# Batch 1's x is loaded ahead of the down weights, and batch 0's x ahead of the vectors, in a decoder layer on one core

### What does this kernel compute?

```python
# x = x + attn(layernorm(x)):  shift mix by one token, then k, v, r
k = xk @ Wk.T; v = xv @ Wv.T; r = sigmoid(xr @ Wr.T)
wkv = scan over tokens of (e1*aa + e2*v) / (e1*bb + e2)      # per channel
attn = (r * layernorm_affine(wkv)) @ Wo.T
# x = x + the same kind of scan, keys layernorm(x), values the context
# x = x + ffn(layernorm(x)):
h = silu(x @ gate.T * gate_s) * (x @ up.T * up_s)            # 1408 wide
ffn = (h @ down.T) * down_s
```

### Which lines change?

SP issues both halves of batch 0's x before `vecs`. The copy of the down weights becomes a step, `copy2`, at the head of SP's list and so at the same place as before; batch 1's two x loads now stand between `words1` and `words2`. All lists but that of POOL are laid out anew (POOL's swaps two neighbouring steps in batches 1 and 3). A step `warm` is defined and stands in no list. The work itself is the same.

```diff
     PE_STEPS = steps("""
-        turn1.0 k0.0 k1.0 v0.0 v1.0 k2.0 k3.0 v2.0 v3.0 r0.0 r1.0 r2.0 r3.0 turn2.0 turn1.1 k0.1
-        return2.0 k1.1 v0.1 v1.1 wo.0 turn3.0 r0.1 r1.1 r2.1 r3.1 k2.1 k3.1 v2.1 v3.1 y.0 flag.0
+        turn1.0 k0.0 k1.0 v0.0 v1.0 k2.0 k3.0 r0.0 r1.0 v2.0 v3.0 r2.0 r3.0 turn2.0 turn1.1 k0.1 k1.1
+        v0.1 return2.0 v1.1 wo.0 turn3.0 r0.1 r1.1 r2.1 k2.1 v2.1 k3.1 v3.1 r3.1 flag.0 y.0 turn4_0.0
...
     DVE_STEPS = steps("""
         stat1_0.0 stat1_1.0 norm0.0 norm1.0 mixk0.0 mixk1.0 mixk2.0 mixk3.0 mixv0.0 mixv1.0 mixv2.0
-        front0.0 mixv3.0 mixr0.0 front1.0 nv0.0 den0.0 num0.0 mixr1.0 part0.0 nv1.0 den1.0 num1.0 fin0.0
-        part1.0 front2.0 mixr2.0 fin1.0 mixr3.0 front3.0 nv2.0 den2.0 num2.0 nv3.0 part2.0 den3.0 num3.0
-        part3.0 fin2.0 fin3.0 stat2_0.0 stat2_1.0 stat1_0.1 stat1_1.1 norm2.0 norm3.0 norm0.1 norm1.1
+        mixv3.0 mixr0.0 front0.0 front1.0 mixr1.0 den0.0 nv0.0 mixr2.0 num0.0 nv1.0 part0.0 den1.0
+        num1.0 part1.0 fin0.0 mixr3.0 fin1.0 front2.0 front3.0 den2.0 nv2.0 num2.0 part2.0 nv3.0 den3.0
+        num3.0 part3.0 fin2.0 fin3.0 stat2_0.0 stat2_1.0 stat1_0.1 stat1_1.1 norm2.0 norm3.0 norm0.1
...
     SP_STEPS = steps("""
-        words1.0 words2.0 xload0.1 xload1.1 ctx2.0 ctx3.0 ctx0.1 ctx1.1 rload0.1 rload1.1 xload0.2
-        xload1.2 xload0.3 ctx2.1 ctx3.1 ctx0.2 out0.0 out1.0 xload1.3 rload0.2 out2.0 rload1.2 out3.0
+        copy2.0 words1.0 xload0.1 xload1.1 words2.0 ctx2.0 ctx3.0 rload0.1 xload0.2 xload1.2 ctx0.1
+        ctx1.1 rload1.1 ctx2.1 ctx3.1 ctx0.2 ctx1.2 out0.0 out1.0 xload0.3 out2.0 xload1.3 rload0.2
...
         @block.sync
         def _(sp):
-            sp.dma_start(vecs[:, :, :], vecs_in.rearrange("p (n c) -> p n c", c=C)).then_inc(vec_in, 16)
...
             load_x(0, 0)
             load_x(0, 1)
+            sp.dma_start(vecs[:, :, :], vecs_in.rearrange("p (n c) -> p n c", c=C)).then_inc(vec_in, 16)
...
             load_words(*ffn_w[0])
-            copy_words(*ffn_w[2])
...
+                elif s == "copy2":
+                    copy_words(*ffn_w[2])
```

More of the change, by code:

```diff
@@ L70, in decoder_layer @@
     PE_STEPS = steps("""
-        turn1.0 k0.0 k1.0 v0.0 v1.0 k2.0 k3.0 v2.0 v3.0 r0.0 r1.0 r2.0 r3.0 turn2.0 turn1.1 k0.1
-        return2.0 k1.1 v0.1 v1.1 wo.0 turn3.0 r0.1 r1.1 r2.1 r3.1 k2.1 k3.1 v2.1 v3.1 y.0 flag.0
-        turn4_0.0 turn4_1.0 up0.0 up1.0 turn2.1 up2.0 up3.0 up4.0 down0.0 return2.1 up5.0 down1.0 up6.0
-        turn1.2 up7.0 wo.1 k0.2 k1.2 v0.2 k2.2 k3.2 up8.0 up9.0 v1.2 v2.2 up10.0 down2.0 up11.0 down3.0
-        down4.0 down5.0 v3.2 down6.0 down7.0 down8.0 down9.0 up12.0 up13.0 turn3.1 up14.0 down10.0
@@ new lines, in decoder_layer @@
+        v0.1 return2.0 v1.1 wo.0 turn3.0 r0.1 r1.1 r2.1 k2.1 v2.1 k3.1 v3.1 r3.1 flag.0 y.0 turn4_0.0
+        turn4_1.0 up0.0 turn2.1 up1.0 up2.0 up3.0 return2.1 up4.0 up5.0 turn1.2 up6.0 wo.1 k0.2 k1.2
+        v0.2 k2.2 v1.2 k3.2 up7.0 down0.0 down1.0 down2.0 down3.0 up8.0 up9.0 v2.2 v3.2 up10.0 up11.0
+        down4.0 down5.0 down6.0 down7.0 turn3.1 up12.0 up13.0 down8.0 down9.0 down10.0 r0.2 up14.0
+        up15.0 up16.0 up17.0 down11.0 up18.0 r1.2 down12.0 down13.0 up19.0 down14.0 up20.0 up21.0
@@ new lines, in decoder_layer @@
+        down15.0 down16.0 down17.0 r2.2 down18.0 down19.0 down20.0 down21.0 y.1 r3.2 turn4_0.1 turn4_1.1
+        up0.1 turn2.2 up1.1 up2.1 up3.1 return2.2 up4.1 down0.1 down1.1 turn1.3 up5.1 wo.2 k0.3 k1.3
+        v0.3 v1.3 k2.3 k3.3 up6.1 up7.1 down2.1 v2.3 v3.3 down3.1 down4.1 up8.1 up9.1 turn3.2 down5.1
+        up10.1 up11.1 down6.1 down7.1 up12.1 up13.1 down8.1 down9.1 down10.1 up14.1 up15.1 r0.3 up16.1
+        up17.1 down11.1 r1.3 r2.3 r3.3 down12.1 up18.1 up19.1 down13.1 down14.1 down15.1 y.2 up20.1
@@ new lines, in decoder_layer @@
+        down16.1 down17.1 up21.1 down18.1 turn4_0.2 down19.1 down20.1 down21.1 up0.2 up1.2 up2.2 up3.2
+        turn4_1.2 up4.2 turn2.3 up5.2 up6.2 down0.2 down1.2 return2.3 up7.2 wo.3 up8.2 up9.2 turn3.3
+        down2.2 down3.2 up10.2 down4.2 down5.2 up11.2 down6.2 down7.2 up12.2 up13.2 down8.2 down9.2
+        down10.2 up14.2 up15.2 up16.2 up17.2 down11.2 down12.2 down13.2 up18.2 down14.2 down15.2 up19.2
+        up20.2 y.3 up21.2 down16.2 down17.2 down18.2 down19.2 turn4_0.3 down20.2 down21.2 up0.3 up1.3
@@ L91, in decoder_layer @@
+        up2.3 up3.3 up4.3 up5.3 up6.3 up7.3 down0.3 down1.3 down2.3 down3.3 down4.3 up8.3 up9.3
+        turn4_1.3 down5.3 up10.3 up11.3 up12.3 down6.3 down7.3 down8.3 down9.3 down10.3 up13.3 up14.3
+        up15.3 up16.3 up17.3 up18.3 down11.3 down12.3 down13.3 down14.3 down15.3 up19.3 up20.3 up21.3
+        down16.3 down17.3 down18.3 down19.3 down20.3 down21.3
         """)
@@ L94, in decoder_layer @@
         norm0.0 norm1.0 share_k0.0 share_k1.0 share_k2.0 share_k3.0 share_v0.0 share_v1.0 share_v2.0
[L95 to L123, removed]
@@ L124, in decoder_layer @@
-        high3.3 silu8.3 silu9.3 silu10.3 silu11.3 high4.3 silu12.3 high5.3 silu13.3 high6.3 silu14.3
-        silu15.3 silu16.3 high7.3 silu17.3 high8.3 silu18.3 silu19.3 silu20.3 high9.3 silu21.3 high10.3
+        share_v3.0 share_r0.0 share_r1.0 share_r2.0 share_r3.0 front0.0 front1.0 part0.0 part1.0
+        front2.0 tanh0.0 tanh1.0 front3.0 part2.0 tanh2.0 part3.0 tanh3.0 weigh0.0 norm2.0 norm3.0
+        norm0.1 norm1.1 weigh1.0 share_k0.1 share_k1.1 share_k2.1 share_k3.1 share_v0.1 share_v1.1
@@ new lines, in decoder_layer @@
+        share_v2.1 share_v3.1 front0.1 front1.1 share_r0.1 share_r1.1 rw0.0 part0.1 rw1.0 rw2.0 rw3.0
+        weigh2.0 weigh3.0 weigh4.0 share_r2.1 share_r3.1 part1.1 sq4.0 sq5.0 norm4.0 norm5.0 xfront0.0
+        xfront1.0 xpart0.0 weigh5.0 xpart1.0 xfront2.0 tanh0.1 xfront3.0 tanh1.1 tanh2.1 xpart2.0
+        xpart3.0 front2.1 front3.1 tanh3.1 part2.1 sq6.0 sq7.0 norm6.0 norm7.0 z4_0_0.0 z4_0_1.0
+        z4_1_0.0 z4_1_1.0 part3.1 silu0.0 silu1.0 high0.0 silu2.0 norm2.1 norm3.1 silu3.0 rw0.1 rw1.1
@@ new lines, in decoder_layer @@
+        norm0.2 rw2.1 rw3.1 norm1.2 silu4.0 high1.0 silu5.0 share_k0.2 share_k1.2 share_k2.2 share_k3.2
+        share_v0.2 silu6.0 share_v1.2 share_v2.2 share_v3.2 sq4.1 norm4.1 sq5.1 norm5.1 front0.2
+        front1.2 part0.2 share_r0.2 share_r1.2 silu7.0 part1.2 high2.0 high3.0 share_r2.2 front2.2
+        silu8.0 silu9.0 front3.2 share_r3.2 silu10.0 silu11.0 part2.2 part3.2 high4.0 high5.0 silu12.0
+        silu13.0 high6.0 xfront0.1 xfront1.1 silu14.0 silu15.0 tanh0.2 silu16.0 silu17.0 xpart0.1
@@ new lines, in decoder_layer @@
+        xpart1.1 xfront2.1 high7.0 silu18.0 high8.0 silu19.0 xfront3.1 silu20.0 silu21.0 xpart2.1
+        high9.0 high10.0 tanh1.2 xpart3.1 tanh2.2 sq6.1 sq7.1 tanh3.2 norm6.1 norm7.1 z4_0_0.1 z4_0_1.1
+        z4_1_0.1 z4_1_1.1 silu0.1 silu1.1 high0.1 norm2.2 norm3.2 silu2.1 silu3.1 rw0.2 rw1.2 rw2.2
+        rw3.2 norm0.3 silu4.1 norm1.3 share_k0.3 share_k1.3 share_k2.3 high1.1 share_k3.3 share_v0.3
+        share_v1.3 share_v2.3 share_v3.3 silu5.1 sq4.2 sq5.2 front0.3 front1.3 high2.1 norm4.2 norm5.2
@@ new lines, in decoder_layer @@
+        part0.3 share_r0.3 share_r1.3 part1.3 share_r2.3 share_r3.3 silu6.1 silu7.1 front2.3 front3.3
+        high3.1 silu8.1 silu9.1 part2.3 high4.1 silu10.1 silu11.1 part3.3 high5.1 silu12.1 silu13.1
+        xfront0.2 xfront1.2 silu14.1 high6.1 xpart0.2 silu15.1 high7.1 silu16.1 silu17.1 xfront2.2
+        xpart1.2 tanh0.3 tanh1.3 tanh2.3 xfront3.2 tanh3.3 xpart2.2 xpart3.2 high8.1 silu18.1 silu19.1
+        high9.1 silu20.1 sq6.2 norm6.2 silu21.1 high10.1 z4_0_0.2 z4_0_1.2 silu0.2 silu1.2 sq7.2 high0.2
@@ new lines, in decoder_layer @@
+        silu2.2 norm7.2 z4_1_0.2 z4_1_1.2 silu3.2 high1.2 silu4.2 norm2.3 norm3.3 silu5.2 silu6.2 rw0.3
+        rw1.3 rw2.3 rw3.3 sq4.3 silu7.2 norm4.3 high2.2 sq5.3 silu8.2 silu9.2 norm5.3 xfront0.3
+        xfront1.3 high3.2 silu10.2 silu11.2 xpart0.3 high4.2 xpart1.3 high5.2 silu12.2 silu13.2
+        xfront2.3 high6.2 silu14.2 silu15.2 silu16.2 xfront3.3 high7.2 xpart2.3 silu17.2 silu18.2
+        xpart3.3 silu19.2 high8.2 high9.2 sq6.3 silu20.2 silu21.2 high10.2 norm6.3 z4_0_0.3 z4_0_1.3
@@ L126, in decoder_layer @@
+        silu0.3 silu1.3 high0.3 silu2.3 silu3.3 high1.3 silu4.3 silu5.3 sq7.3 norm7.3 silu6.3 silu7.3
+        high2.3 high3.3 silu8.3 z4_1_0.3 z4_1_1.3 silu9.3 high4.3 silu10.3 silu11.3 silu12.3 high5.3
+        silu13.3 high6.3 silu14.3 silu15.3 silu16.3 silu17.3 high7.3 silu18.3 silu19.3 high8.3 silu20.3
+        high9.3 silu21.3 high10.3
         """)
@@ L129, in decoder_layer @@
         stat1_0.0 stat1_1.0 norm0.0 norm1.0 mixk0.0 mixk1.0 mixk2.0 mixk3.0 mixv0.0 mixv1.0 mixv2.0
-        front0.0 mixv3.0 mixr0.0 front1.0 nv0.0 den0.0 num0.0 mixr1.0 part0.0 nv1.0 den1.0 num1.0 fin0.0
-        part1.0 front2.0 mixr2.0 fin1.0 mixr3.0 front3.0 nv2.0 den2.0 num2.0 nv3.0 part2.0 den3.0 num3.0
-        part3.0 fin2.0 fin3.0 stat2_0.0 stat2_1.0 stat1_0.1 stat1_1.1 norm2.0 norm3.0 norm0.1 norm1.1
```

(83 more changed lines are left out.)

### What does the profiler show before the change?

The page is one execution under the profiler, slowest core; times in us unless marked ns, Lnnn a source line. Parts: engine busy times, 40 slices in busy tenths (PEclk is TensorE's granted clock), DMA queues, the critical chain, the costliest instruction groups (busy, mean ns, idle before and its releaser), DMA issues.

```text
span 596.1 us, 7498 instructions
## 1 busy us (share of the span) xinstructions
PE 535.3 (90%) x2658; PEld 383.0 (64%) x2658; DVE 458.4 (77%) x742; ACT 350.4 (59%) x551; POOL 52.1 (9%) x155
## 2 busy tenths in 40 slices
PE   2999269878779999999959999999899999999995
PEld 2444134333369546788659446887668699999994
DVE  5899568889988398999958579999955499845243
ACT  4736648666565656688646466767464386634221
POOL 2000210200033020000013020000021100001000
PEclk9999669978969999999979999999999999999999
DMA  8999800011040000010240000010030010000001
GB/s 304 412 304 369 322 0 0 2 36 35 4 138 2 0 1 0 11 43 19 90 124 1 0 1 0 2 54 18 1 124 2 1 54 36 1 1 36 1 36 38
DMA packets 14264, 39.08 MB, mean 66 GB/s; under 512 B 1233, under 2 KB 1233, under 8 KB 14033
## 3 DMA queue, kind: packets, MB, share of 16 engines
q1 hardware_dynamic: 14224, 38.57, 18.5%
HBM read 34.37 MB, written 12.85 MB: 79 GB/s over the span
## 4 chain that ended last, share of the span: by engine, by line
PE 74%; DMA 10%; DVE 7%; issue 3%; SPq 2%; ACT 2%; POOL 2%; DVEq 0%; POOLq 0%; ACTq 0%
PE gu L653 27%; PE bank L569 20%; PE dacc L583 12%; PE bank L631 9%; PE bank L558 5%; DMA down_words<-in_down_t 4%; DMA gate_words<-in_gate_t 3%; DMA t_mixv<-in_x 3%; PE bank L608 1%; DVE t_otile L1076 1%; DVE t_slot L880 1%; DVE t_stats L906 1%; DVE t_z L872 1%; DVE t_st L1018 1%; ACT L676 1%
## 5 line engine op out<-in xcount | busy, mean ns | idle before, releaser
L653 PE MATMUL gu<-t_z4h,t_gate 128*128 128x256 f32 x352 | 93.1, 297 | 1.3 <-DVE t_h L1055 0.7
L653 PE MATMUL gu<-t_z4l,t_gate 128*128 128x256 f32 x352 | 88.5, 284 | 0.0
L653 PE MATMUL gu<-t_z4h,t_up 128*128 128x256 f32 x352 | 87.2, 281 | 0.0
L653 PE MATMUL gu<-t_z4l,t_up 128*128 128x256 f32 x352 | 87.2, 281 | 0.0
L805 ACT ACTIVATE t_h<-gu,t_fsc 128x256 f32<-128x256 f32 x88 | 40.8, 472 | 55.5 <-PE gu L653 50.4
L583 PE MATMUL dacc<-t_down,t_hh 128*128 128x512 f32 x176 | 71.0, 403 | 0.8 <-DVE t_otile L1076 0.8
L653 PEld LDWEIGHTS gu<-t_z4h,t_gate 128*128 128x128 f32 x352 | 67.4, 191 | 6.7 <-issue 3.2
L653 PEld LDWEIGHTS gu<-t_z4l,t_gate 128*128 128x128 f32 x352 | 67.4, 192 | 2.5 <-issue 1.7
L583 PE MATMUL dacc<-t_down,t_hl 128*128 128x512 f32 x176 | 68.9, 391 | 0.0
L676 ACT ACT_TABLE_LOAD x52 | 66.7, 1283 | 1.7 <-PEq L1114 0.7
L653 PEld LDWEIGHTS gu<-t_z4h,t_up 128*128 128x128 f32 x352 | 66.6, 189 | 0.0
(11 more groups left out here) (128 smaller groups left out, 931.1 us busy)
## 6 DMA issues: line engine op xcount, KB each, us to landing
t_mixv<-in_x SPq DMA_DIRECT2D x8, 512.0 KB, 5.7
t_xres<-in_x SPq DMA_DIRECT2D x8, 512.0 KB, 4.6
t_ctxt<-in_ctx_t SPq DMA_DIRECT2D x16, 256.0 KB, 2.9
out<-t_otile SPq DMA_DIRECT2D x16, 256.0 KB, 3.0
gate_words<-in_gate_t SPq DMA_DIRECT2D x1, 2816.0 KB, 17.2
up_words<-in_up_t SPq DMA_DIRECT2D x1, 2816.0 KB, 24.9
t_gate<-gate_words SPq DMA_DIRECT2D x1, 2816.0 KB, 16.4
down_words<-in_down_t SPq DMA_DIRECT2D x1, 2816.0 KB, 23.7
```

The lines of the kernel that those rows point to most:

```text
L653: last = pe.matmul(gu[u % 2][:, side, :], as_read(w[:, k, i * P:(i + 1) * P], exact), as_read(part[:, k, hf * HALF:(hf + 1) * HALF], exact ...
```

### How long did it take before?

| | |
|---|---|
| time, median of 3 (range) | 597.04 us (596.83 to 597.43) |
| the profiled execution: its time, its span | 597.9 us, 596.1 us |
| busy: PE, DVE, ACT | 535.3 us (90%), 458.4 us (77%), 350.4 us (59%) |
| PE busy and granted clock, 20 to 45 us | 25.00 of 25 us, 1.00 |
| the same, 55 to 77 us | 7.16 of 22 us, 0.72 |
| the same, 77 to 100 us | 18.92 of 23 us, 0.82 |
| the same, 160 to 175 us | 8.13 of 15 us, 0.66 |
| the same, 210 to 300 us | 88.90 of 90 us, 1.00 |
| DMA, 20 to 45 us | 353 GB/s, engines full |
| longest single wait of PE between 55 and 100 us | 12.0 us, for the normalised x of batch 1 (L914) |

### Faster or slower?

New time over old: 0.9878, so faster.

The changed kernel takes 589.55 us (589.12 to 589.87), against 596.93 us (596.41 to 597.43) for the kernel before: ratio 0.9878, 95% interval 0.9864 to 0.9892, so 7.4 us faster. 594.3 us was forecast, with 589.5 as the lower end of the range. The profiled execution took 589.12 us, its span is 587.2 us.

The account below looks back on a forecast made before the run. The prediction took latencies of batches 0 and 1 to bound the kernel until about 175 us, then mostly PE. 597.0 - 4.6 + 2.8 = 595.2 us, less 1 us for shorter gap and new lists, gave 594.3 us; range 589.5 to 598.5.

Parts of the forecast that it names:

- only its own 4.63 us can be won: Start of batch 1's statistics: x ahead of the down weights wins only DVE's 4.63 us wait, DVE being busy until 67.4 us.
- landing forecast near 65 us: SP's queue: batch 1's x, behind the up weights alone, lands near 65 us; the down weights cost 8 us.
- The vectors behind x cost 2.8 us: Kernel start: vectors land near 6.4 us behind both x halves, so statistics start near 8.1 us, 2.8 us late.
- 1 us for the shorter gap and the new lists together: PE's gap around 60 to 77 us shortens, saving some slow matmuls behind it; with the new lists, 1 us gained.
- slower case: New lists lose on DVE or ACT what earlier x wins; late vectors' 2.8 us reach the end: 599.8 us.
- some 50: Down weights' load, sent at 55.15 us: claimed to be needed only some 50 us later, so x could go ahead.

### Why was the prediction wrong?

**The main cause.** The gain comes from one swap, batch 1's x ahead of the down weights. Alone, on otherwise untouched lists, it took the kernel from 596.38 to 589.27 us. It moved the landing of x from 71.51 and 72.03 us (two profiles) to 64.49 us (63.91 us or before in the other profile, where DVE did not wait for it). That is 7.0 to 8.1 us, and 7.1 us came out at the end. From the start of batch 1's statistics on, both kernels take the same time within the spread of their executions: 522.3 and 524.1 us before, 522.0 and 523.5 us with the swap. So the gain lies at that start.

**The step that failed: "only its own 4.63 us can be won".** These 4.63 us were DVE's wait for batch 1's x in the profile of the kernel before. That the wait is what the swap gives back was right, and the landing forecast near 65 us agrees with the 64.49 us seen when the swap is made alone. The size of the wait was wrong: the swap gave 7.1 us. The wait had been read from a single execution as if it were a property of the kernel, but it is a difference of two times that do not move together. The landing is set by the chain of transfers. DVE's readiness is set by PE, and PE was slow in just that execution, in two places. The first 16 matmul records of batch 0 took 10.15 us, as the clock rose only at 20.43 us, in their middle; where the clock was up before they began (12.55 us) they took 7.67 us. And the clock fell again at 61.39 us, so that the 13 transposes whose result DVE needs for its statistics just ahead (`turn2` of batch 0) took 3.03 us instead of 1.64. A second profile of the unchanged kernel, with 9.26 us for the matmuls and 1.64 us for the transposes, had DVE ready at 65.2 us instead of 67.4 and a wait of 6.28 us. With 7.66 us for the matmuls, as with x ahead, DVE is ready at 63.6 to 63.9 us; an estimate from these rows is that it would then have waited 7.6 to 8.4 us for a landing at 71.5 to 72.0 us. The profiled execution had taken 597.9 us, above all three timed ones (596.83 to 597.43), so it was not a typical one. But that time could not show the size of the wait: in the kernel before, a late DVE hides behind the same late landing. Why the clock rises earlier or later stays open.

**"The vectors behind x cost 2.8 us": right.** The statistics began at 8.09 us (8.1 was forecast). The delay reaches the end: with x ahead and the vectors late on the old lists the kernel took 592.56 us, 3.3 us more than with x ahead alone, and the changed kernel gains 3.6 us when the vectors go first again (585.91 against 589.55 us). It was no help that x itself was issued 0.4 us earlier, since DVE's list puts the work on the vectors first.

**"1 us for the shorter gap and the new lists together": too small.** From batch 0's FFN on, the new order alone gave 3.8 us: with the old order put back there the kernel took 593.58 us, ratio 0.9942, and with the new order the ratio is 0.9878. The prediction took PE to be bound by its own work behind 175 us and did not look for the waits left there. The largest was 5.96 us at the transposes of batch 1 near 305 us, and the change moves `r3.2` into just that place. The lists up to batch 0's FFN gave nothing that shows. Nor do quicker matmuls behind a shorter gap of PE, which were part of this term: the stretches behind the statistics of batch 1, given above, differ by less than two executions of one kernel do, so a part of 1 us could neither be seen nor ruled out.

**The sum.** By the ratios, step by step: x ahead -7.2 us, vectors late +3.2, new lists up to batch 0's FFN +0.5 (not told apart from nothing), new lists from there -3.8; together -7.3 us, measured -7.4. The forecast had -4.6, +2.8 and -1.0. Each gain was too small and the cost about right, so the direction held and the size did not. That the measured time still touches the lower end of the range, 589.5 us, is owed to the width of the range and not to its terms; its own slower case, 599.8 us, lay outside the range. One reading was off without harm: the down weights are first used at 184.36 us, some 130 us after their load went out and not some 50.

**The clock and the queue.** In the two profiles of the kernel before, which is the same program, the clock record first rises at 20.43 and at 18.46 us; over eight profiles with the same work at the start it rises 3.5 to 11.3 us after PE's first matmul. On this chip the Trainium skill, "TensorE: Matmul & The Clock Gate", "What's actually happening", says that the monitor behind PE's clock runs free of the kernel, so that the moment of the rise varies, by a stated 500 ns either way; it also reports 6, 11 or 14 slow matmuls for one and the same kernel. The traces agree that the moment varies with nothing in the kernel changed, but by more than that 500 ns.

x issued at 50.92 us landed at 64.49 us, behind the up weights, which had landed at 63.2 us; it landed at 71.5 to 72.0 us when the down weights stood ahead as well. "DMA: Bandwidth & Descriptors", "Queues, rings and completion order", in the Trainium skill, says that each transfer engine takes the descriptors of a ring in order. The traces agree.

### What carries over to other kernels?

A wait that ends with a transfer is the gap between two chains, that of the queue and that of the engines. Before its length is used as the gain, find out from a second profile, or from how quick the matmuls ahead of it were, how far it moves. In one queue, order the loads by when they are needed, and check what stands first in the list of the engine that needs them: a small load that gates work ahead of the big one's goes first. And where a diff moves a step into a place on PE's list, look up the wait that stood at that place, even in a stretch where PE is 95% busy (94.81 of the 100 us from 300 to 400 us in the kernel before).
